# Storing transposed activations in one stage of a graph network and multiplying them in the next, with one dynamic address per group of slices

**Profile.** The page is one execution under the profiler, slowest core; times in us unless marked ns, Lnnn a source line. Parts: engine busy times, 40 slices in busy tenths (PEclk is TensorE's granted clock), DMA queues, the critical chain, the costliest instruction groups (busy, mean ns, idle before and its releaser), DMA issues. The chain is left out here.

```text
span 5644.0 us, 104606 instructions
## 1 busy us (share of the span) xinstructions
PE 4248.0 (75%) x20702; PEld 3012.5 (53%) x20703; DVE 3464.8 (61%) x11450; ACT 2394.0 (42%) x5908; POOL 3489.3 (62%) x3294
## 2 busy tenths in 40 slices
PE   1899488777777436666599999995566688888887
PEld 0888455444545225555466777764455444444444
DVE  3999257676776268787623333335666567777776
ACT  0999345555555234444333333321221143444433
POOL 2777588756788826346552223446557677777776
PEclk9999798787877558888899999997667799999998
DMA  3999446655555335555454444435666344444445
GB/s 66 313 328 331 138 105 154 146 134 137 141 134 129 83 92 160 143 156 146 133 136 122 128 123 126 129 104 123 132 128 129 76 115 122 122 118 116 118 111 102
DMA packets 949405, 783.04 MB, mean 139 GB/s; under 512 B 86768, under 2 KB 805645, under 8 KB 948974
## 3 DMA queue, kind: packets, MB, share of 16 engines
q1 hardware_dynamic: 795038, 568.31, 35.3%
q0 software_dynamic: 139104, 197.12, 16.4%
q10 hardware_dynamic: 14832, 13.51, 1.2%
HBM read 430.30 MB, written 359.82 MB: 140 GB/s over the span
## 5 line engine op out<-in xcount | busy, mean ns | idle before, releaser
L875 PE MATMUL relate_pm<-relate_mk,const_Wrel 128*128 128x512 f32 x1616 | 757.4, 624 | 80.3 <-DVE relate_mk L781 80.3
L1400 POOL DMA_INDIRECT norm_ring<-t_h,const_gidx x391 | 386.2, 988 | 628.9 <-PE norm_sums L1471 466.9
L1581 POOL DMA_INDIRECT attend_ring<-t_nodeq,const_qidx x392 | 626.8, 1599 | 119.5 <-issue 119.2
L1400 POOL DMA_INDIRECT weigh_ring<-t_h,const_gidx x391 | 383.2, 980 | 385.1 <-PE weigh_sums L1471 171.7
L738 POOL DMA_INDIRECT relate_got<-t_state,relate_gi x416 | 478.3, 1150 | 146.5 <-issue 123.7
L1400 POOL DMA_INDIRECT close_ring<-t_mix,const_gidx x391 | 398.8, 1020 | 267.3 <-issue 105.8
L875 PEld LDWEIGHTS relate_pm<-relate_mk,const_Wrel 128*128 128x128 f32 x1616 | 316.8, 202 | 451.7 <-issue 300.2
L1565 POOL DMA_INDIRECT attend_ring<-t_node,const_gidx x392 | 403.4, 1029 | 235.9 <-issue 112.2
L781 DVE SCALAR_TENSOR_TENSOR relate_mk<-relate_marks,relate_ehT 128x512 f32<-128x512 uint8 x808 | 500.4, 687 | 61.1 <-ACT relate_ehT L838 42.5
L750 POOL DMA_INDIRECT t_sums<-relate_row,relate_si x392 | 437.8, 1117 | 123.1 <-issue 118.6
L1471 PE MATMUL close_sums<-close_ring,close_pick 128*128 x1568 | 314.5, 382 | 165.9 <-DVE close_pick L1431 118.8
(11 more groups left out here) (297 smaller groups left out, 10013.4 us busy)
## 6 DMA issues: line engine op xcount, KB each, us to landing
t_node<-enter_hp SPq DMA_DIRECT2D x97, 512.0 KB
t_state<-close_xo SPq DMA_DIRECT2D x97, 260.0 KB
relate_x<-t_state SPq DMA_DIRECT2D x97, 260.0 KB
t_sums<-const_zeros SPq DMA_DIRECT2D x97, 258.0 KB
relate_ag<-t_sums SPq DMA_DIRECT2D x97, 258.0 KB
enter_x<-in_x_dram SPq DMA_DIRECT2D x97, 256.0 KB
t_xb<-enter_xb SPq DMA_DIRECT2D x97, 256.0 KB, 3.4
t_nodeq<-enter_hq SPq DMA_DIRECT2D x97, 256.0 KB
```

The source lines that it names most:

```text
L875: te.matmul(self.pm[g.half % len(self.pm)][:, :], self.c["Wrel"][:, r, :], self.mk[:, r % self.MK], start=r == 0, stop=r == self.R - 1).th ...
L1400: pl.indirect_dma_start(out=self.ring[:, (t % RING) * D:(t % RING + 1) * D], out_offset=None, in_=self.table[:, :], in_offset=bass.Indirec ...
L1581: pl.indirect_dma_start(out=self.ring[:, (t % RING) * 2 * D + D:(t % RING + 1) * 2 * D], out_offset=None, in_=self.side_table[:, :], in_of ...
```

**Old kernel.**

- median of three runs: 5646.73 us (5642.9 to 5655.19)
- the profiled execution / its span: 5645.72 us / 5644.0 us
- busy: PE, DVE, ACT, POOL: 75%, 61%, 42%, 62%
- stretch 900 to 1950 us (attend): PE, DVE, POOL busy; granted clock: 775.71, 698.42, 785.10 us; 0.76
- stretch 1950 to 2810 us (weigh): 503.75, 617.66, 425.10 us; 0.79
- stretch 2810 to 3835 us (norm): 995.75, 325.18, 376.04 us; 0.99
- stretch 3835 to 4560 us (most of close): 432.57, 439.28, 478.81 us; 0.70

**Task.**

```python
def _sage_conv(x, src, dst, Wl, Wr, b):
    msg_sum = jax.ops.segment_sum(x[src], dst, num_segments=n)
    agg = msg_sum / jnp.maximum(deg, 1.0)[:, None]
    return agg @ Wl + x @ Wr + b

h = _sage_conv(x, src, dst, W1l, W1r, b1)              # 128 -> 256
h = (h - bn_mean) * jax.lax.rsqrt(bn_var + BN_EPS) * bn_gamma + bn_beta
h = jax.nn.relu(h)
out = _sage_conv(h, src, dst, W2l, W2r, b2)            # 256 -> 128
...
x = x + out
```

**Patch.** Norm multiplies only by the left half of W2 (128 columns), no longer loads `x2` nor adds `b2`, and stores `fT` (512 KB per block) where it stored `part`. Close loads `x2` and `fT`, and TensorE, after the steps and the clear of a block, makes `x + b2 + root product` in PSUM: `x` by the identity, a row of ones by `b2`, then eight products by the right half of W2. In close the registers of the next step are now loaded after that work, and no longer inside the loop (`apart`). In attend the ring's rows of a group of four tiles are addressed from one dynamic slice with constant offsets; so are the picks, and weigh's picks no longer copy their 16 columns first. Attend's straight-line prologue is a turn of eight blocks shorter.

```diff
-        if self.weighted:
-            if not isinstance(i, int):
-                dve.wait_ge(self.pick_done, i * 2)
-            dve.tensor_copy(self.near[:, :, :], self.c["near"][:, :, bass.ds(column, SPAN)])
-            dve.drain()
+        near = self.c["near"][:, :, bass.ds(column, SPAN)]
...
-                    last = dve.tensor_scalar(self.pick[:, k], self.c["iota"][:, :], self.near[:, 0, k:k + 1],
-                                             self.near[:, 1, k:k + 1], ALU.is_equal, ALU.mult)
+                    last = dve.tensor_scalar(self.pick[:, k], self.c["iota"][:, :], near[:, 0, k:k + 1],
+                                             near[:, 1, k:k + 1], ALU.is_equal, ALU.mult)
...
-    def places(self, k):
+    def rows(self, k):
...
-        return (g % self.QUADS) * (Q * 2 * D)
+        at = (g % self.QUADS) * (Q * 2 * D)
+        return self.ring[:, bass.ds(at, Q * 2 * D)].rearrange("p (q w) -> p q w", w=2 * D)
...
-            last = dve.scalar_tensor_tensor(self.z[:, q], self.ring[:, bass.ds(at + (q * 2 + 1) * D, D)], 0.0, self.c["We2"][:, :], ALU.max, ALU.mult,
+            last = dve.scalar_tensor_tensor(self.z[:, q], rows[:, q, D:2 * D], 0.0, self.c["We2"][:, :], ALU.max, ALU.mult,
...
-            laps(sp, body, DEPTH, 10)
+            laps(sp, body, DEPTH, 8)
...
 def sage_layer(nc, a, c, s):
...
-                    part_stored.drained(sp, g)
-                    x_loaded.load(sp, x, s["x2"], g)
...
-                    part_stored.store(sp, s["part"], x, g)
+                if g := t.at(3):
+                    sp.wait_ge(f_done, g.n * 2 + 2)
+                    sp.dma_start(hidden(s["ft"], g), fT[:, g.slot(4)]).then_inc(ft_stored[g.slot(4)], 16)
...
-                if g := t.at(4):
-                    k = g.slot(8)
-                    x_loaded.landed(dve, g)
-                    dve.tensor_tensor(x[:, k], x[:, k], over_q(c["b2"], P), ALU.add)
-                    dve.drain()
-                    done(dve, prod_done, g)
-                    dve.tensor_tensor(x[:, k], q4(po[:, :], 2 * D)[:, :, D:2 * D], x[:, k],
-                                      ALU.add).then_inc(part_done, 1)
...
-                            last = te.matmul(po[:, q * 2 * D:(q + 1) * 2 * D], fT[:, g.slot(2), k, q * P:(q + 1) * P],
-                                             c["W2"][:, k, :], start=k == 0, stop=k == 1)
+                            last = te.matmul(po[g.slot(2)][:, q * P:(q + 1) * P], fT[:, g.slot(4), k, q * P:(q + 1) * P],
+                                             c["W2"][:, k, 0:D], start=k == 0, stop=k == 1)
...
 def close_layer(nc, a, c, s):
...
-                    loaded.load(sp, x, s["part"], g)
+                    loaded.load(sp, x, s["x2"], g)
+                    sp.dma_start(fT[:, g.slot(4)], hidden(s["ft"], g)).then_inc(ft_loaded[g.slot(4)], 16)
...
-                    dve.tensor_tensor(xo[:, k, :, 0:D], ag[:, g.slot(2)], x[:, g.slot(4)], ALU.add).then_inc(x_done, 1)
+                    dve.tensor_tensor(xo[:, k, :, 0:D], q4(pr[g.slot(2)][:, :]), ag[:, g.slot(2)], ALU.add).then_inc(x_done, 1)
...
-            until, prepare = m.tensor_start(te, apart=False)
+            until, prepare = m.tensor_start(te)
...
                     m.tensor_block(te, until, g)
+                    loaded.landed(te, g)
+                    g.filled(te, ft_loaded)
+                    ahead(te, x_done, g, 2)
+                    out = pr[g.slot(2)]
+                    te.matmul(out[:, :], c["ident"][:, :], x[:, g.slot(4)].rearrange("p q w -> p (q w)"),
+                              start=True, stop=False, skip_group_check=True)
+                    te.matmul(out[:, :], c["ones"][:, :], c["b2s4"][:, :, :].rearrange("p q w -> p (q w)"),
+                              start=False, stop=False, skip_group_check=True)
+                    for q in range(Q):
+                        for k in range(2):
+                            last = te.matmul(out[:, q * P:(q + 1) * P], fT[:, g.slot(4), k, q * P:(q + 1) * P],
+                                             c["W2"][:, k, D:2 * D], start=False, stop=q == Q - 1 and k == 1,
+                                             skip_group_check=True)
+                    last.then_inc(prod_done, 1)
                     prepare(g)
```

More of the change, by code:

```diff
@@ L1214, in _ @@
             dve.memset(c["one"][:, :], 1.0)
+            dve.memset(c["ones"][:, :], 1.0)
+            dve.tensor_copy(c["b2s4"][:, :, :], over_q(c["b2"], 1))
             dve.tensor_scalar(c["minus"][:, :], c["ident"][:, :], -1.0, None, ALU.mult)
@@ L1374, in __init__ @@
         self.pick = ph.sb("pick", [P, SPAN, P])
-        self.near = ph.sb("near", [P, 2, SPAN]) if weighted else None
         self.sums = ph.ps("sums", (P, 4 * GROUP))
@@ L1426, in picks @@
                 for k in range(lo, lo + half_span):
-                    last = dve.tensor_scalar(self.pick[:, k], self.c["iota"][:, :], self.near[:, 0, k:k + 1],
-                                             self.near[:, 1, k:k + 1], ALU.is_equal, ALU.mult)
+                    last = dve.tensor_scalar(self.pick[:, k], self.c["iota"][:, :], near[:, 0, k:k + 1],
+                                             near[:, 1, k:k + 1], ALU.is_equal, ALU.mult)
             else:
-                near = self.c["near"][:, 0, bass.ds(column + lo, half_span)]
                 last = dve.tensor_tensor(self.pick[:, lo:lo + half_span],
                                          self.c["iota"][:, :].unsqueeze(1).to_broadcast([P, half_span, P]),
-                                         near.unsqueeze(2).to_broadcast([P, half_span, P]), ALU.is_equal)
+                                         near[:, 0, lo:lo + half_span].unsqueeze(2).to_broadcast([P, half_span, P]), ALU.is_equal)
             last.then_inc(self.pick_done, 1)
@@ L1587, in add_side @@
             pl.sem_inc(self.rows_done, 1)
-    def places(self, k):
+    def rows(self, k):
         g = k * -1 + (EG - 1)
-        return (g % self.QUADS) * (Q * 2 * D)
+        at = (g % self.QUADS) * (Q * 2 * D)
+        return self.ring[:, bass.ds(at, Q * 2 * D)].rearrange("p (q w) -> p q w", w=2 * D)
     def score_quad(self, dve, k):
-        at = self.places(k)
+        rows = self.rows(k)
         if not isinstance(k, int):
@@ L1608, in scale_quad @@
     def scale_quad(self, act, k):
-        at = self.places(k)
+        scaled = self.rows(k)
         if not isinstance(k, int):
@@ L1616, in scale_quad @@
         for q in range(Q):
-            rows = self.ring[:, bass.ds(at + q * 2 * D, D)]
-            last = act.activation(rows, rows, ACT.Copy, scale=self.att[:, q:q + 1])
+            last = act.activation(scaled[:, q, 0:D], scaled[:, q, 0:D], ACT.Copy, scale=self.att[:, q:q + 1])
         last.then_inc(self.quad_done, 1)
@@ L1883, in body @@
                     dve.tensor_tensor(xo[:, k], xo[:, k], h1[:, g.slot(4)], ALU.add).then_inc(r1_done, 1)
-            laps(dve, body, DEPTH, 10)
+            laps(dve, body, DEPTH, 8)
             dve.wait_ge(m.half_done, 2 * SLICES)
@@ L1927, in body @@
                            ACT.Relu).then_inc(h1_done, 1)
-            laps(act, body, DEPTH, 10)
+            laps(act, body, DEPTH, 8)
         @block.tensor
@@ L1967, in body @@
                     last.then_inc(gt_done, 1)
-            laps(te, body, DEPTH, 10)
+            laps(te, body, DEPTH, 8)
 def weigh_layer(nc, a, c, s):
@@ L2086, in _, with hidden @@
             laps(te, body, DEPTH, 4)
+def hidden(table, g):
+    first = g.n * -2 * P + (NG - 1) * 2 * P
+    return table[bass.ds(first, 2 * P), :].rearrange("(k p) j -> p k j", p=P)
 def sage_layer(nc, a, c, s):
@@ L2094, in sage_layer @@
         h = ph.sb("h", [P, 4, Q, D])
-        x = ph.sb("x", [P, 8, Q, D])
         ag = ph.sb("ag", [P, 2, Q, D])
@@ L2098, in sage_layer @@
         hT = ph.sb("hT", [P, 2, Q * P])
-        fT = ph.sb("fT", [P, 2, 2, Q * P])
+        fT = ph.sb("fT", [P, 4, 2, Q * P])
         mix = ph.sb("mix", [P, 4, Q, D])
@@ L2102, in sage_layer @@
         pf = ph.ps("pf")
-        po = ph.ps("po", (P, 2 * GROUP))
+        po = [ph.ps(f"po{k}") for k in range(2)]
         h_loaded = Stream(ph, "h_loaded", 4)
-        x_loaded = Stream(ph, "x_loaded", 8)
         mix_stored = Stream(ph, "mix_stored", 4)
-        part_stored = Stream(ph, "part_stored", 8)
-        names = ("ht", "hT", "agt", "agT", "pre", "f", "prod", "mix", "part")
-        ht_done, hT_done, agt_done, agT_done, pre_done, f_done, prod_done, mix_done, part_done = (
+        ft_stored = ph.sems("ft_stored", 4)
+        names = ("ht", "hT", "agt", "agT", "pre", "f", "prod", "mix")
+        ht_done, hT_done, agt_done, agT_done, pre_done, f_done, prod_done, mix_done = (
             ph.sem(n + "_done") for n in names)
@@ L2127, in body @@
                     mix_stored.store(sp, s["mix"], mix, g)
-                    done(sp, part_done, g)
-                    part_stored.store(sp, s["part"], x, g)
+                if g := t.at(3):
+                    sp.wait_ge(f_done, g.n * 2 + 2)
```

(40 more changed lines are left out.)

**Predicted.** The prediction took TensorE to bound norm but not close, with TensorE waiting on VectorE's picks in attend and weigh. It summed 5647 - 155 + 160 - 60 = 5592 us, 8 in 10 between 5520 and 5685.

**Outcome.** Run time went up by 1.4%.

| | before | after |
|---|---|---|
| median | 5644.81 us (4 runs) | 5726.27 us (5714.64 to 5736.01, 4 runs) |
| ratio | | 1.014, 95% interval 1.012 to 1.0159 |
| profiled execution / span | 5645.72 / 5644.0 us | 5736.01 / 5734.2 us |
| DMA moved | 783.04 MB | 834.38 MB |

The change made the kernel slower by 81 us, where a gain of 55 us was forecast; the time lies above the forecast's range.

A forecast was written before the change was run, and what follows sets the result against it.

The forecast's parts named there:

- the addresses: Attend and weigh: a shorter VectorE path to the picks TensorE waits on, 30 us gained per stage, 60 in all.
- the move: Norm and close: moving the products saves 155 us in norm and adds 160 in close, about even at +5 us.
- these two products: Close, on TensorE: `x` and `b2` added by products, 1.02 us each per block at the full clock.
- TensorE binds norm, and halving the products' width takes 1.67 us per block: Norm: products by W2 lose 1.67 us per block, 164 us over 98 blocks, taken as 155.
- Close has idle time on TensorE, and goes from 5.8 to 7.7 us per block, 160 us in all: Close: added products and register work cost 131 us over 69 blocks, 160 with the other 29 and the clock.
- The register work follows the root products and stays in the open: Close: register work follows the root products as in weigh, where it left 1.35 us before the clear.
- The clock may not be full: Close: added products priced at the full clock; a possibly lower clock is part of taking 160 us, not 131.
- One dynamic address gives 30 us in weigh and 30 us in attend: Weigh: perhaps 0.4 us less per step; attend: perhaps 1 us less per group; partly hidden, 30 us each.
- The strongest other side: Close: register work showing in full, 2.5 us per block, at a low clock adds 260 us; kernel about 5690 us.

**Why the prediction was wrong.**

The main cause of the loss: the products that norm gave up freed less time of TensorE than the work that close took on. With this move alone, and the addresses, weigh's copy and attend's prologue put back as before, the kernel took 5736.4 us, 1.75% more than before. Norm's products by W2 took 341 us before and 191 after, in the part that the trace holds; close got root products of 211 us, and with them two products per block that have no counterpart in norm, `x` by the identity (112.8 us) and a row of ones by `b2` (111.8 us). VectorE had made both additions in norm beside a TensorE that was busy for 973 of 996 us. With these two given back to VectorE, in close, and the rest of the change kept, the kernel took 5644.5 us in place of 5726.27, no more than before the change. So they are what turned the move into a loss.

The forecast had these two products in its sum, at nearly their price. What it had wrong is the balance and the other half of the change: it put the move at +5 us and the addresses at -60, where the move alone measured +93 us and the addresses alone +28.

Point by point:

- **TensorE binds norm, and halving the products' width takes 1.67 us per block.** The mechanism was right, the term mis-sized: 155 us were forecast, and norm fell by 121, from 996 to 875 us. The median block with one step went from 10.02 to 8.67 us, 1.35 us less. TensorE's busy time fell by 140 us and its idle time rose by 19, from 22.7 to 41.5 us. 16 us of that stand before the products by W2 (11.6 to 27.6 us), of which 10 are longer waits for ScalarE's activations; in a block without a step TensorE waits 1.63 us for them. The forecast took one price from two timeline rows, multiplied it by 98 and took off 9 us.
- **Close has idle time on TensorE, and goes from 5.8 to 7.7 us per block, 160 us in all.** The total was near, 168 us (603 to 771), by two errors that cancel. The 69 blocks that the forecast counted went from 5.76 to 7.41 us each, 113 us in place of 131, as less register work stayed in the open. The other 29 blocks grew by 55 us in place of 29. The table of the profile before calls 3835 to 4560 us most of close; it holds all of close, which ends at 4443, and the start of relate.
- **The register work follows the root products and stays in the open.** Right in place, but half the size: 72.8 us of issue now stand before the steps, 0.74 us per block where 1.35 had been put. Placed ahead of the root products it made the kernel 90 us slower still, 5816.76 us.
- **The clock may not be full.** It nearly was: the granted clock of close rose from 0.68 to 0.96, and the sums over edges there took 211.8 us of TensorE where they had taken 314.5. The levels are 1.2 and 2.4 GHz. The Trainium skill, page "TensorE: Matmul & The Clock Gate", section "What's actually happening", says that the slower level is the default and that activity releases the faster one; the trace agrees, as TensorE's busy share of close rose from 0.60 to 0.85 with the clock. The forecast had priced the added work at the full clock, though the clock of close was 0.68, and named the doubt; no row of its own showed the rise, so this was luck. Without it close would have grown by more.
- **One dynamic address gives 30 us in weigh and 30 us in attend.** This step failed in size and in sign. With the address changes alone the kernel took 5673.19 us, 0.55% more than before. In weigh each of the eight picks got a register operation of 93 ns of its own, where one copy of 175 ns with one operation of 69 ns had served them all; weigh went from 677 to 697 us. With the copy kept and the rest of the address changes in, the kernel took 5619.12 us and weigh 644. In attend nothing was gained: the 4.53 us of issue before a first score were read as the work of four separate addresses, but the score instruction carries four register operations per group before and after, and its issue waits were 85.6 us before and 84.4 us with the addresses alone.
- **The transfers of close had no term.** Close loads 512 KB more per block. In the kernel after this hardly showed: TensorE waited 5.9 us for `fT`. Once the two products were off TensorE, leaving these loads out brought the kernel from 5644.5 to 5579.32 us.
- **The strongest other side was close's register work at a low clock, 5690 us.** The side was right and the reason wrong: the clock was high, and the register work took 73 us where 2.5 us per block had been put.

By the stages of the two traces, the forecast missed by terms of one sign: norm 34 us, close 8, attend and weigh together 96 (60 forecast as a gain, 36 measured as growth), and relate 14. That is 152 us, where the medians lie 134 above the forecast: the time between the stages fell by 7 us, and the profiled execution of the kernel after was 10 us above its median. Of the 36 us of attend and weigh, the kernel with the addresses alone shows 24. Relate, whose source is the same, took 1138 to 1141 us in the three kernels without the move, and 1145 to 1162 us in the five with it. Why is open. Attend lay between 1322 and 1344 us over all kernels without an order that the addresses explain, and the kernel after had the longest.

The two halves of the diff do not add up either: the move alone took 5736.4 us and with the addresses 5726.27, where the addresses alone had cost 28. The intervals of the first two ratios overlap, and close was 790 us in the one and 771 in the other. So how much of the miss belongs to each half depends on which is put in first, and the reason is open; in either order the move cost far more than 5 us, and the addresses never gave 60.

**What to carry to other kernels.**

Before work moves from a full stage to one with idle time, price it anew where it goes: additions that a half-idle engine made beside a full one became 225 us of matrix products on the engine that then bound the new stage, and the tensor that carried the work across (512 KB per block) cost another 65 us once that engine was relieved. In both places looked at here, an operand at a dynamic address was paid for per instruction: count the sequencer's register operations in the trace before and after, and keep a small copy that serves many instructions (with it weigh took 644 us, without it 697). Try the reload of a sequencer's registers behind the longest queue of products: in close that was worth 90 us.

**What was not expected of the hardware.**

- VectorE's sequencer takes 93 ns for each pick with its two scalars at a dynamic address (776 operations for the 776 picks of the 97 steps whose address is dynamic), even though all share one base; constant offsets on that base took no operation away from the scores in attend (388 before, 388 after).
- A product with one row of weights took as long as a full one: the row of ones by `b2` took 111.8 us for 98 blocks of 512 columns in f32, `x` by the identity 112.8 us.
- With the copy kept, forming the address before a wait in place of after it went with 33 us less in weigh (677 to 644 us), the reason argued only.
